# First graph layer in four spans of edges: one span's rows summed by bin while the next is scattered, as float32 rows

## The diff under test

The 101 turns of the layer 0 loop become four spans of 40, 28, 21 and 12 turns, each with bins and chunks of its own. While a span is scattered, its loop sums the chunks of the span before: two chunks a step in the second and third span, three in the fourth. A row becomes 33 float32 values and the node's number, the product and the one-hot matrix are float32 too, and each chunk's sums of 128 rows go to a table in memory, as the order of chunks is not that of bins. The 208 chunks of the last span are summed in a pass of their own, 4 in a block. A final matmul joins: for each of 128 node places, in blocks of 12, ten 128-chunk tiles are multiplied by a matrix that says which bin a chunk belongs to. The node's new x, its normalisation and the self part follow there block by block, ahead of layer 1, with node n in bin n // 128. In the loop the digits of the destination come as a DMA broadcast in place of a matmul, and ScalarE scales the message out of PSUM.

```diff
 BC = 2 * CH
-PW = PARTS * FW + 1
+PW = FW + 1
...
+SHARES = (0.395, 0.275, 0.21)
+LAST = 4
+LO = 12
...
+def spans_of(pairs):
+
+    first = [round(pairs * share) for share in SHARES]
+    return first + [pairs - sum(first)]
...
+    n_of = spans_of(G2)
+    Q = len(n_of)
+    start_of = [sum(n_of[:k]) for k in range(Q)]
+    each = [-(-(n_of[k] * 2 * GE // SLOTS + RM) // (n_of[k + 1] * BC)) for k in range(Q - 1)]
+    ch_of = [n_of[k + 1] * BC * each[k] for k in range(Q - 1)]
+    least = sum(ch_of) + n_of[-1] * 2 * GE // SLOTS + RM
+    NCH = -(-least // P) * P
+    KT = NCH // P
+    ch_of.append(NCH - sum(ch_of))
+    first_ch = [sum(ch_of[:k]) for k in range(Q)]
+    KA = (first_ch[1] // P, first_ch[2] // P - 1)
...
+    sums_tab = table("sums_tab", (NCH, P * FW))
+    binned = table("binned", ((TRASH + P) * SLOTS, PW))
+    digits = table("digits", (1, G * GE), bf16)
...
+            sums_sb = sb(lay0, "sums_sb", [P, 4, EM, FW])
             mlp_ps = pb(lay0, "mlp_ps", [P, 2, 512])
             pick_ps = pb(lay0, "pick_ps", [P, 512])
             rank_ps = pb(lay0, "rank_ps", [P, 512])
+            sums_ps = pb(lay0, "sums_ps", [P, 2, 512])
 
             picks = pick_ps[:, 0:CT * FW].rearrange("p (t f) -> p t f", f=FW)
             ranks = rank_ps[:, 0:CT * RM].rearrange("p (t b) -> p t b", b=RM)
...
+                def clear_rows(first, rows, j):
+
+                    q = -(-rows // (n_of[k] * P))
+                    sp.dma_start(binned[bass.ds(first + j * (P * q), P * q), :].rearrange("(p q) f -> p (q f)", q=q),
+                                 zeros[:, 0:q * PW]).then_inc(blank, 16)
...
+                            if k:
+                                if s == 0:
+                                    for c in range(BC):
+                                        sp.wait_ge(sent[c], R * (start_of[k] * 16 * CT) + 16)
+                                        sp.sem_inc(passed, 1)
+                                    sp.wait_ge(blank, blanks_before(R, k))
+                                    sp.sem_inc(passed, 1)
+                                n = each[k - 1] * HALF_B
+                                fi = fold_i + r * n_of[k] + j
+                                sp.wait_ge(summed, (fi * 2 + s - 1) * HALF_B + 2 + HALF_B)
+                                sp.sem_inc(passed, 1)
+                                row = (j * 2 + s) * (n * SLOTS) + first_ch[k - 1] * SLOTS
+                                sp.dma_start(feed[:, s, 0:n].rearrange("p k s f -> p k (s f)"),
+                                             binned[bass.ds(row, n * SLOTS), :].rearrange("(k p s) f -> p k (s f)", p=P, s=SK)).then_inc(feed_in[s], 16)
...
-                        pe.wait_ge(rows_read, i * BC + c + 1)
-                        nc.tensor.matmul(rows_ps[:, c % 2, :], place_val[:], digit_sb[:, s, q * CT * P:(q + 1) * CT * P],
-                                         start=True, stop=True).then_inc(rows_ready, 1)
...
+                    with pe.Fori(0, R) as r, pe.Fori(0, n_of[k]) as j:
...
+                        for c in range(BC):
...
+                            h = q % 2
+                            pe.wait_ge(silu_done, i * BC + c + 1)
+                            if q < 2:
+                                last = nc.tensor.matmul(mlp_ps[:, h, :], w1_bd[:], rad_sb[:, s, h * 512:(h + 1) * 512],
+                                                        start=True, stop=True)
+                            else:
+                                last = nc.tensor.matmul(mlp_ps[:, h, :], w2_bd[:], hid1[:, h, :], start=True, stop=True)
+                            last.then_inc(mlp_ready, 1)
+
+                            pe.wait_ge(bin_ready, i * BC + c + 1)
+                            earlier(c).then_inc(ranked, 1)
+
+                            pe.wait_ge(pick_ready, i * BC + c + 1)
+                            pe.wait_ge(msg_ready, i * BC + c + AHEAD)
+                            for t in range(CT):
+                                for a in range(PARTS):
+                                    last = nc.tensor.matmul(picks[:, t, :], pick[:, c % 2, t, :], win_sb[:, s, a, :],
+                                                            start=(a == 0), stop=(a == PARTS - 1))
+                            last.then_inc(picked, 1)
+                            pe.wait_ge(rank_read, i * BC + c + 1)
+                            others(c)
+
+                            if k:
+                                m = each[k - 1]
+                                pe.wait_ge(low_ready, fi * BC + c + 1)
+                                pe.wait_ge(sums_ready, fi * BC + c + 1)
+                                for x in range(m):
+                                    for t in range(SK):
+                                        last = nc.tensor.matmul(sums_ps[:, c % 2, x * FW:(x + 1) * FW], low_oh[:, c % 2, x * SK + t, :],
+                                                                feed[:, s, q * m + x, t, 0:FW], start=(x == 0 and t == 0),
+                                                                stop=(t == SK - 1), skip_group_check=True)
+                                last.then_inc(summed, 1)
 
...
+                            act.wait_ge(sent[c], i * (16 * CT) + 16)
+                            act.wait_ge(picked, i * BC + c + 1 + 2)
+                            for t in range(CT):
+                                last = nc.scalar.activation(load_f[:, c, t, 0:FW], picks[:, t, :], ACT.Copy,
+                                                            scale=w_sb[:, s, q * CT + t:q * CT + t + 1])
+                            last.then_inc(msg_ready, 1)
+
+                            if k:
+                                m = each[k - 1]
+                                act.wait_ge(sums_out[c % 4], (fi * 2 + c // 4) * 16 + 16)
+                                act.wait_ge(summed, fi * BC + c + 1 + 2 + HALF_B)
+                                nc.scalar.activation(sums_sb[:, c % 4, 0:m, :].rearrange("p k f -> p (k f)"), sums_ps[:, c % 2, 0:m * FW],
+                                                     ACT.Copy).then_inc(sums_ready, 1)
+                                act.wait_ge(sums_ready, fi * BC + c + 1 + 2)
+                                act.dma_start(sums_tab[bass.ds((j * BC + c) * m + first_ch[k - 1], m), :].rearrange("k (p f) -> p k f", f=FW),
+                                              sums_sb[:, c % 4, 0:m, :]).then_inc(sums_out[c % 4], 16)
...
-                        nc.vector.tensor_tensor(msg[:], picks, w_sb[:, s, tiles].unsqueeze(2).to_broadcast([P, CT, FW]),
-                                                ALU.mult).then_inc(msg_made, 1)
-                        nc.vector.tensor_tensor(where[:, c, :], slot[:], spare[:, tiles], ALU.add).then_inc(where_ready, 1)
-                        dve.wait_ge(part_made, i * (2 * BC) + 2 * c + 1)
-                        nc.vector.tensor_tensor(left[:], msg[:], load_b[:, c, :, 0:FW], ALU.subtract).then_inc(left_made, 1)
-                        dve.wait_ge(part_made, i * (2 * BC) + 2 * c + 2)
-                        nc.vector.tensor_tensor(load_b[:, c, :, 2 * FW:3 * FW], left[:], load_b[:, c, :, FW:2 * FW],
-                                                ALU.subtract).then_inc(msg_ready, 1)
...
+                            nc.vector.tensor_tensor(in_bin[:, c % 2], iota_1[:].unsqueeze(1).to_broadcast([P, CT, RM]),
+                                                    bin_no[:, tiles].unsqueeze(2).to_broadcast([P, CT, RM]),
+                                                    ALU.is_equal).then_inc(bin_ready, 1)
+                            dve.wait_ge(picked, i * BC + c + 1)
+                            nc.vector.tensor_scalar(pick[:, c % 2, :, :].rearrange("p t e -> p (t e)"), dig_sb[:, s, q * CT * P:(q + 1) * CT * P],
+                                                    node_col[:], None, ALU.is_equal).then_inc(pick_ready, 1)
+
+                            dve.wait_ge(sent[c], i * (16 * CT) + 16)
+                            nc.vector.tensor_copy(load_f[:, c, :, PW - 1:PW], low_i[:, tiles].unsqueeze(2))
+                            dve.wait_ge(ranked, i * BC + c + 1)
+                            nc.vector.tensor_tensor(slot_at[:], ranks, in_bin[:, c % 2], ALU.mult).then_inc(rank_read, 1)
+                            dve.wait_ge(rank_read, i * BC + c + 1)
+                            linked(nc.vector.tensor_reduce(slot[:], slot_at[:], axis=AX, op=ALU.add))
+                            nc.vector.tensor_tensor(where[:, c, :], slot[:], spare[:, tiles], ALU.add).then_inc(where_ready, 1)
+
+                            if k:
+                                m = each[k - 1]
+                                if q == 0:
+                                    dve.wait_ge(feed_in[s], fi * 16 + 16)
+                                dve.wait_ge(summed, fi * BC + c + 1 + HALF_B)
+                                for x in range(m):
+                                    for t in range(SK):
```

(176 more changed lines are left out.)

660 lines of the change are left out of this document (310 added, 350 removed).

## The computation

```python
def reference(x, src, dst, edge_attr_4, edge_attr_8, edge_weight, W1, b1, W2, b2, W3, b3, Ws, Wv):
    # 12500 nodes x 32 features, 412500 edges sorted by dst; MUL = 8
    h = relu(layernorm(x))
    # layer 0: edge (src, dst) adds w * (h[dst] - h[src]) to row src
    x = x + segment_sum(edge_weight[:, None] * (h[dst] - h[src]), src)
    h = relu(layernorm(x))
    # layer 1: a radial MLP gives each edge four 8x8 matrices
    r = silu(silu(edge_attr_8 @ W1 + b1) @ W2 + b2) @ W3 + b3
    m = messages(h[src], edge_attr_4, r)         # scalar and vector paths, 32 values
    return x + self_part(h, Ws, Wv) + segment_sum(m, dst) / 4
```

## Baseline

| what | value |
|---|---|
| measured time, median of 3 | 9566.17 us |
| profiled execution, its own time | 9570.72 us |
| its span | 9568.9 us |
| PE busy | 7216.7 us (75%) |
| DVE busy | 6905.4 us (72%) |
| POOL busy | 6263.4 us (65%) |
| ACT busy | 3445.2 us (36%) |

### One profiled run, no edit

The page is one execution under the profiler, slowest core; times in us unless marked ns, Lnnn a source line. Parts: engine busy times, 40 slices in busy tenths (PEclk is TensorE's granted clock), DMA queues, the critical chain, the costliest instruction groups (busy, mean ns, idle before and its releaser), DMA issues. The chain is left out here.

```text
span 9568.9 us, 166386 instructions
## 1 busy us (share of the span) xinstructions
PE 7216.7 (75%) x42965; PEld 4626.6 (48%) x42966; DVE 6905.4 (72%) x21845; ACT 3445.2 (36%) x9819; POOL 6263.4 (65%) x6486
## 2 busy tenths in 40 slices
PE   2777877887877787784444388888888888888888
PEld 1333333333333333332333266666666666666666
DVE  5777777777777777775666577777777777777777
ACT  1222222222222222220000055555555555555555
POOL 1777777777777777772000077777777777777776
PEclk6666666666666666665555588888888888888888
DMA  4111111111111111112333422222222222222222
GB/s 154 52 50 52 52 50 52 52 50 53 52 50 52 52 50 53 52 50 75 92 92 93 81 48 42 42 44 44 44 44 44 44 44 44 44 43 42 43 44 47
DMA packets 733790, 528.31 MB, mean 55 GB/s; under 512 B 454380, under 2 KB 674801, under 8 KB 731041
## 3 DMA queue, kind: packets, MB, share of 16 engines
q1 hardware_dynamic: 493808, 259.71, 12.2%
q0 software_dynamic: 208000, 149.21, 7.6%
q10 hardware_dynamic: 31964, 119.18, 3.2%
HBM read 301.71 MB, written 227.90 MB: 55 GB/s over the span
## 5 line engine op out<-in xcount | busy, mean ns | idle before, releaser
L880 POOL DMA_INDIRECT hs<-h_tab,idx_sb x3232 | 3070.9, 950 | 2093.6 <-DMA base_sb<-base_f 1109.8
L687 POOL DMA_INDIRECT binned<-load_b,where x3232 | 3174.9, 982 | 1079.7 <-issue 945.5
L957 PE MATMUL paths_ps<-w_sb,hid_sb 65*128 65x256 f32 x6472 | 1773.9, 422 | 596.1 <-DVE parts L1078 594.0
L967 PE MATMUL acc_ps<-parts,onehot 128*128 128x248 f32 x6464 | 1792.9, 430 | 71.6 <-DVE parts L1078 71.6
L957 PEld LDWEIGHTS paths_ps<-w_sb,hid_sb 65*128 65x128 f32 x6472 | 1301.4, 208 | 1002.3 <-DVE parts L1078 817.3
L967 PEld LDWEIGHTS acc_ps<-parts,onehot 128*128 128x128 f32 x6464 | 1438.6, 223 | 319.4 <-DVE parts L1078 99.2
L910 ACT ACTIVATE scaled<-hs,sh_sb 128x32 f32<-128x32 f32 x3232 | 773.6, 310 | 1803.5 <-DMA hs<-h_tab,idx_sb 1790.2
L1061 DVE TENSOR_TENSOR prod<-paths_ps,scaled 128x256 f32<-128x256 f32 x2424 | 877.7, 418 | 322.6 <-ACT scaled L910 322.5
L917 ACT ACTIVATE dist<-iota_row,delta 128x128 f32<-128x128 f32 x3232 | 1020.1, 386 | 2.3 <-DVE delta L1042 2.3
L534 PEld LDWEIGHTS rank_ps<-in_bin,ones_b 128*128 128x128 bf16 x2424 | 254.7, 124 | 1561.5 <-DVE in_bin L651 1361.6
L534 PE MATMUL rank_ps<-in_bin,ones_b 128*128 128x294 bf16 (+2 forms) x2424 | 521.6, 348 | 562.4 <-DVE in_bin L651 562.4
(11 more groups left out here) (178 smaller groups left out, 8805.8 us busy)
## 6 DMA issues: line engine op xcount, KB each, us to landing
hid_sb<-hidden SPq DMA_DIRECT2D x406, 256.0 KB
hidden<-hid ACTq DMA_DIRECT2D x202, 512.0 KB, 2.7
feed<-binned SPq DMA_DIRECT2D x114, 800.0 KB, 4.5
binned<-load_b,where POOLq DMA_INDIRECT x3232
hs<-h_tab,idx_sb POOLq DMA_INDIRECT x3232, 2.4
rad_sb<-in_radial_dram SPq DMA_DIRECT2D x202, 64.0 KB
binned<-zeros ACTq DMA_DIRECT2D x1, 11200.0 KB, 37.6
sh_sb<-in_sh_col_dram SPq DMA_DIRECT2D x203, 32.0 KB
```

The lines of the kernel that those rows point to most:

```text
L687: pool.indirect_dma_start(binned, bass.IndirectOffsetOnAxis(ap=where[:, c, t:t + 1], axis=0), load_b[:, c, t, :], None).then_inc(sent[c], 16)
L880: pool.indirect_dma_start(hs[:, s, t, :], None, h2_tab, bass.IndirectOffsetOnAxis(ap=idx_sb[:, s, t:t + 1], axis=0)).then_inc(got[c], 16)
L957: last = nc.tensor.matmul(paths_ps[:, c % 2, t, :], hid_sb[:, s, e:e + P], w3_sb[:], start=True, stop=True)
L967: last = nc.tensor.matmul(acc_ps[:, s, 0:RC], onehot[:, c % 2, t, :], parts[:, c % 2, t, :], start=(q == 0 and t == 0), stop=(q == CH - 1 ...
```

## A guess before measuring

The prediction took a serial loop in the 488 summing steps to bound the kernel: about 1,560 us more there, 640 us less in the separate pass, some 930 us more in sum, so 10,500 us, range 9,750 to 11,100 us.

## Measured

New time over old: 1.1659, so slower.

The changed kernel takes 11150.34 us (median of 4 runs, 11131.67 to 11167.37) against 9565.66 us before (median of 4): the ratio is 1.1659, 95% interval 1.1645 to 1.1673. It is 1,585 us slower. The four runs of the changed kernel lie within 36 us of each other; three kernels of the experiments ran once, and their distances from the changed kernel, 771 us and more, are far beyond that.

A forecast was written before the change was run, and what follows sets the result against it.

The forecast's parts named there:

- What paced the loop before: First layer's edge loop: GpSimd's scatters set the pace, four to a step, 808 steps of about 5.2 us.
- The serial loop: Summing steps: products wait for compares, next MLP and ranks wait for products, next compares for ranks; about 9.5 us.
- The price of the products: Summing step on PE: two chunks are 8 float32 products, or 16 weight loads of 0.22 us, 3.6 us.
- The step at the low clock: Two-chunk summing step: products, MLP, ranks, VectorE's work and 0.4 us for addresses and semaphores, about 9.5 us.
- the size of the step in the sum: Summing steps taken at 8.0 us with two chunks and 10.0 us with three, about 1,560 us more.
- What the shorter pass gives: Separate summing pass: 208 chunks instead of 912, about 370 us instead of 1,006, 640 us less.
- The way to the other side: Loads overlap products, clock rises, summing steps take 6.0 and 7.0 us, kernel ends at 9,420 us; faster 0.16.

## Looking back

### Why the prediction was wrong in its size and right in its mechanism

The kernel became 1,585 us slower, ratio 1.1659 (1.1645 to 1.1673). The main cause is a serial loop that the change made of the 488 steps in which it sums. PE works in order; the products of a step stand last and wait for VectorE's one-hot compares; the next step's MLP and rank matmuls stand behind the products; and VectorE needs the rank before it comes to the next compares. With the products moved one step later and nothing else changed, the kernel took 9,851 us in place of 11,150, and a two-chunk step 7.0 us in place of 9.3.

- **What paced the loop before.** The prediction said GpSimd's scatters, at about 5.2 us a step. Right: 808 steps took 4,160 us, 5.15 us each, and of the 1,080 us in which GpSimd stood idle before a scatter 945 were its own issue and no wait for another engine. The 320 steps that do not sum take 5.02 us in the changed kernel.
- **The serial loop.** The prediction named it. Right: the products moved one step later took 1,300 us off with all the work left in, and three quarters of the compares left out, on an engine that was busy 44% of the time, took 771 us off.
- **The price of the products.** It was put at 16 weight loads of 0.22 us, 3.6 us for two chunks, from a float32 load of the kernel before. Measured: 3.49 us of loads and, overlapping them, 3.62 us of products in a step at the low clock. Right. The Trainium skill, "TensorE: Matmul & The Clock Gate", section "Weight-path perf modes — Fast Weight Load (FWL) and DoubleRow", says that weights which are not float32 can be loaded faster and float32 ones gain nothing. The traces agree. Two rows of the summing pass of the kernel before (start, us, engine, what), and a window of that pass for its clock (third number from the end):

```profile
5382.69 0.41 PEld L738 LDWEIGHTS lap_ps<-feed,low_oh 128*128 128x128 bf16 x12 [0.57 <-issue]
5382.70 0.52 PE L738 MATMUL lap_ps<-feed,low_oh 128*128 128x33 bf16 x12 [0.47 <-issue]
...
4385.00:5380.00 995.00, 463.15 (x10703) 370.44 (x10704) 666.39 (x3581) 0.00 (x0) 0.00 (x0) 0.50 0.32 93
```

Twelve bfloat16 loads of 128 columns follow each other in 0.41 us (0.035 us each), sixteen float32 ones in 3.49 us (0.22 us each), both at the low clock.

- **The step at the low clock.** It was worked out as about 9.5 us with two chunks. Measured: 9.31 us in the mean, and 9.6 us for a step that ran at the low level throughout. That estimate was right (its MLP, 1.8 us, was a mean over both levels; at the low one it took 2.0), and it was then left.
- **The step that failed: the size of the step in the sum.** The prediction took 8.0 and 10.0 us, between the 9.5 us at the low clock and 6.8 us near full speed, because layer 1, with more float32 work, shows a clock of 0.88. The steps took 9.31 and 11.97 us. 392 x 1.31 + 96 x 1.97 = 703 us, more than the whole miss of 650 us, and it put the time over the range's end of 11,100 us. Of this, 67 us are no matter of the clock: VectorE waited once at the start of each of the three summing spans for the first rows to be read back, a term that the sum did not have. The rest goes with a mean clock that fell from 0.63 to 0.57 instead of rising towards 0.88. PE's idle time in the loop, 1.5 us a step until the compares end, is not the reason for it, or not the whole: with the products one step later that wait was gone and PE busy 93% of the time, at 0.60, where the kernel before had 80% busy at 0.63 and layer 1 has 83% at 0.88. In the separate pass for the last 208 chunks, of the same float32 products alone, PE was busy 354.7 of 355 us at 0.50. So another stage's clock could not be carried over by the amount of work; what sets it here stays open.
- **What the shorter pass gives.** The prediction had 370 us for the last 208 chunks and 640 us saved, with the joining set against layer 1's prologue. Measured: 377 us from the last scatter to the joining, then 152 us for the joining and what follows it, against 1,109 us for both before: 580 us saved. Nearly right; the joining costs some 50 us more than what stood behind the pass before (1,109 less the pass's 1,006). Not seen was a shorter preparation: the first scatter goes out 73 us earlier. The 320 steps without sums gave another 43 us.
- **The way to the other side.** It needed a higher clock and loads hidden behind the products, and a step of 6 us. Neither came: the clock fell, and the loads, one behind the other at 0.22 us each at the low clock, set the pace of the products.

In the best order that was tried, the change is still 2.9% slower. There PE is nearly always busy, with float32 products that take more of its time than the products of three bfloat16 parts did: 1.71 us a chunk in the separate pass of the changed kernel against 0.52 us of twelve bfloat16 instructions in that of the kernel before, both at the low clock. With that order and a quarter of the products, which leaves out three quarters of the sums' rows, the kernel took 9,045 us, 526 us under the kernel before: that is about what was to be gained by overlapping if the sums cost PE little. A kernel with later products and bfloat16 parts was not tried, so whether it reaches that stays open.

### What to carry to other kernels

When work is put into a loop that has room on every engine, first draw the loop of waits: what stands behind the new work in its engine's order, and does the new work's own input come out of that? If so its time adds to the step, and the engines' idle time is no room; issue it one step later (here 1,300 of 11,150 us). Price a narrow float32 product by its weight loads (here 3.49 us of loads in 3.62 us of products), and take the clock at the level that the stage already has, not at that of another stage (here 0.63 became 0.57, not 0.88).

### What was not expected of the hardware

TensorE's mean granted clock does not follow PE's busy share in the trace. Four stretches: 80% busy at 0.63 (first edge loop before), 80% at 0.57 (changed kernel), 93% at 0.60 (products one step later), 83% at 0.88 (layer 1). The separate pass of the changed kernel is the far end: PE busy 354.7 of 355 us, and a clock of 0.50, the low level all the way. A mean of 0.60 is a mixture of the two levels, 1.2 and 2.4 GHz. The timeline of the kernel with the products one step later shows them in two steps in a row, by the same pair of MLP matmuls:

```profile
3004.08 2.05 PE L656 MATMUL mlp_ps<-hid,w_bd 128*128 128x512 f32 x2
...
3010.25 1.10 PE L656 MATMUL mlp_ps<-hid,w_bd 128*128 128x512 f32 x2
```

The pair takes 2.05 us in one and 1.10 us in the other, and PE stood idle for 0.3 us between them. The Trainium skill, "TensorE: Matmul & The Clock Gate", section "What's actually happening", says that the throttled state is the default and activity releases it. The timeline agrees that there are two levels; but a PE that the trace shows 93% busy had the high level for only about a fifth of the time (0.60 is 0.50 and a fifth of the way to 1.00), and one that it shows busy throughout never had it. Both were at work on narrow float32 products bound by their weight loads. Whether that is what keeps the clock down was not tested, and their amount alone does not order the rows: the three-chunk steps of the kernel with later products have more of them, are as busy (559 of 600 us), and have 0.65.
